# Three waits of TensorE moved behind a quarter of segment sums, and ScalarE's exponentials moved ahead of the third quarter's evictions, in a fused graph attention, mixer and FFN kernel

## The chip, the cores and the metric

The kernel runs on one core of one Trainium2 chip. The metric is the device time in microseconds of one execution; three timed runs of the kernel before are given below.

## The reference, cut to what matters

The input has 6250 nodes of 256 features and 100000 edges sorted by destination. A layer norm feeds two branches: a graph attention (GNN) over the edges and a row-wise "mix" branch. Their sum with the input goes through a second layer norm and an FFN for the top half of the rows.

```python
scores = leaky_relu(s_src[src] + s_dst[dst], negative_slope=0.2)
m = segment_max(scores, dst)
e = exp(scores - m[dst])
denom = segment_sum(e, dst)
msgs = hh[src] * (e / denom[dst])[:, :, None]
out = segment_sum(msgs, dst)
...
h = logmap0(proj(x)); h = conv1d(h, w_qkv); h = batchnorm(h)       # mix: one token per node
...
vk = einsum('ngdl,ngel->ngde', v, k); out = einsum('ngde,ngdl->ngdl', vk, q)
out = out / (sum(v, -1) + ATT_EPS); fx = proj(expmap0(conv1d(out, w_res) + b_res))
```

The norms in `proj` and `expmap0` are square roots of row sums of squares. In the kernel these are "the roots".

## The kernel before

The kernel has three parts: a prologue, the stage `edges_and_mix`, and the combination with the FFN. The change is in the second.

**Edges.** The edges lie in 50 steps of 16 tiles with 128 edges each. A turn `i` does four steps ("slots", `q` = 0 to 3), and there are 13 turns, the last with two steps. Turns 1 to 10 are a hardware loop on each engine, and turns 0, 11 and 12 are written out. For each tile of a step GpSimd gathers 128 rows of the table into a ring of four steps. VectorE adds the scores (L1520 to L1525), takes running maxima (L1531 to L1539), builds one-hot matrices `S` (L1548), and multiplies the rows by the weights (L1559). TensorE multiplies `S` by the rows (L1766, "the sums"), and ScalarE evicts each result to the ring (L1655). A tile's sums are one matmul, shown as two records. The results take turns on three PSUM banks, so the fourth sum of a quarter needs the first one evicted.

**The order inside a slot.** A slot has four quarters `p` = `k` = 0 to 3. In each, every engine does a piece of the mix branch and then a hook with a quarter of the step's edge work (four tiles). TensorE's hook of quarter 2 runs in this order: the four sums, the first eight one-hot products of the step after next (`dst_scores`, L1737), and the transposition of the next step's weights (`turn_weights`, L1753), which waits for ScalarE's exponentials. ScalarE's hook of quarter 2 runs the four evictions, then `weigh` (a copy of one column, L1640, and the exponential, L1641), and then `copy_weights` (L1648), which waits for the transposition and for VectorE's last messages with the old weights.

**The mix branch.** It works on blocks of 512 nodes, one per turn. In slot 0 TensorE brings in the next block (`pe_in`, L951) and ScalarE evicts it (`act_in`, L1088) and squares it (`act_square`, L1098). VectorE adds the squares (`add_square`, L1246). ScalarE takes the roots of the row sums (L1123, L1126), and VectorE works out the scale from them (`dve_scale`, from L1273). TensorE spreads the scale over a bank (`pe_spread`, L1000). In slot 3 ScalarE takes the second root (L1132).

**The banks of the row sums.** The three row sums (`sum_a`, `sum_b`, `sum_o`) and the one-hot products' results lie in the same PSUM bank `pb[4]`. TensorE therefore waits until the sums have been read before it writes the products: for the roots in slots 0 and 3, and for VectorE's copy (`read_s1`, L1251) in slot 2. These waits stand ahead of the four sums of quarter 2:

```python
if p == 2:
    self.root.wait(pe, i, 1)        # slot 0, end of pe_q0, ahead of hook(2)
```

Between a square root and an exponential ScalarE loads another function table. The profile shows this as a load at L1641 in slots 0 and 3.

Of the kernel before, what the change touches and what calls it, by code (L numbers as in the profile page):

```python
# [39 lines left out]
TA = -(-NS // 4)  # L40
# [578 lines left out]
class Mix:  # L619
# [255 lines left out]
    def pe_slot(self, pe, i, q, hook):  # L875

        for p in range(4):
            if q == 0:
                self.pe_q0(pe, i, p)
            elif q == 1 and p < 3:  # L880
                if self.more(i):
                    self.pe_in(pe, i + 1, 3 + p)
            elif q == 1:
                self.pe_last(pe, i, 0)
            elif q == 2:
                self.pe_q2(pe, i, p)
            else:
                if self.more(i):
                    self.pe_b(pe, i + 1, p)
                if p == 2:  # L890
                    self.root.wait(pe, i, 2)
            hook(p)

    def pe_row_sums(self, pe, i, q):
# [5 lines left out]
        elif q == 3:  # L900
            self.pe_sum_o(pe, i)

    def pe_q0(self, pe, i, p):

        if p == 0 and self.more(i):
            self.pe_turn(pe, i + 1)
        if p == 0:
            self.pe_key(pe, i, 3)
        elif p == 3:
            self.pe_spread(pe, i)  # L910
        if p and self.more(i):
            self.pe_in(pe, i + 1, p - 1)
        if p == 2:
            self.root.wait(pe, i, 1)

    def pe_q2(self, pe, i, p):

        if p != 1:
            self.pe_last(pe, i, (1, 1, 2, 3)[p])
        if p == 2 and self.more(i):  # L920
            self.s1_read.wait(pe, i + 1, 1)

    def pe_b(self, pe, b, p):

# [396 lines left out]
def edges_and_mix(nc, ctx, sem, L):  # L1321
# [7 lines left out]
    MIX = Mix(nc, sem, L)  # L1329
# [41 lines left out]
    def steps(i):  # L1371

        return range(4) if not isinstance(i, int) or i < TA - 1 else range(NS - 4 * (TA - 1))

    def all_turns(eng, body):
        body(0)
        with eng.Fori(1, TA - 2) as i:
            body(i)
        body(TA - 2)
        body(TA - 1)  # L1380

    def before_end(i, q, ahead):

        return not isinstance(i, int) or 4 * i + q + ahead < NS
# [4 lines left out]
    with nc.Block() as block:  # L1389
# [230 lines left out]
        @block.scalar  # L1620
        def _(s):
            act = nc.scalar.activation

            def extra_dst():

                for n in range(NX):
                    t = s.value_load(L["tau_i"][0:1, n:n + 1], min_val=0, max_val=NTL - 1)
                    s.dma_start(x_dst[n // NC][:, (n % NC) * P:(n % NC + 1) * P],
                                A["windows"][bass.ds(t, 1), :].to_broadcast([P, P])).then_inc(x_dst_in[n // NC], 16)

            def copy_scores(i, q):

                scT_ready.wait(s, i, q + 1)
                act(score[:, 1:P], scT[:, 1:P], ACT.Copy).then_inc(score_out.sem, 1)

            def weigh(i, q):

                shifted.wait(s, i, q + 1)
                first = isinstance(i, int) and i == 0 and q == 0
                act(hist[:, bass.ds(4 * i + q, 1)], top[:, 1:2] if first else top[:, 0:1], ACT.Copy).then_inc(hist_out.sem, 1)  # L1640
                act(w, w, ACT.Exp).then_inc(weighed.sem, 1)  # L1641

            def copy_weights(i, q):

                wT_ready.wait(s, i, q + 1)
                if not (isinstance(i, int) and i == 0 and q == 0):
                    msg_ready.wait(s, i, 4 * q)
                act(weight, wT, ACT.Copy).then_inc(w_copied.sem, 1)  # L1648

            def evict(i, q, k):  # L1650

                for e in range(4):
                    c = 4 * k + e
                    summed.wait(s, i, q * NC + c + 1)
                    act(rows[:, q, c, :].rearrange("p (h r) -> p h r", r=ROW)[:, :, 1:ROW],  # L1655
                        Z[z_of[q * NC + c]].rearrange("p (h r) -> p h r", h=H), ACT.Copy).then_inc(sum_out.sem, 1)

            MIX.act_start(s, extra_dst)
            MIX.act_rows(s, 0)
            MIX.act_turn(s, 0)  # L1660
            for n in range(QC):
                MIX.act_in(s, 0, n)
                MIX.act_square(s, 0, n)
            copy_scores(0, 0)
            weigh(0, 0)
            copy_weights(0, 0)
            MIX.act_rows(s, 1)
            for p in range(1, 4):
                MIX.act_b(s, 0, p)

            def store_sums(i, q):

                sum_out.wait(s, i, (q + 1) * NC)
                s.dma_start(sums_d[bass.ds((4 * i + q) * (P * NC), P * NC), :].rearrange("(r c) d -> r c d", c=NC),
                            rows[:, q, :, :]).then_inc(sums_stored[q].sem, 16)

            def body(i):
                for q in steps(i):
                    def hook(k):
                        if k == 1 and before_end(i, q, 1):  # L1680
                            copy_scores(i, q + 1)
                        evict(i, q, k)
                        if k == 2 and before_end(i, q, 1):
                            weigh(i, q + 1)
                            copy_weights(i, q + 1)
                        if k == 3:
                            store_sums(i, q)
                    MIX.act_slot(s, i, q, hook)
            all_turns(s, body)
            for q in (2, 3):  # L1690
                MIX.act_slot(s, TA - 1, q, lambda k: None)
            MIX.act_fx(s, TA - 1)
            s.wait_ge(MIX.fx_stored.sem, 16 * NB)
            s.wait_ge(MIX.fx_sq.sem, 4 * NB)
            s.wait_ge(end_chain, SHIFTED)
            act(ends_w[0:H], ends_w[0:H], ACT.Exp).then_inc(end_chain, 1)
            s.wait_ge(end_chain, SUMMED)
            act(end_sums.rearrange("p (h r) -> p h r", r=ROW)[:, :, 1:ROW],
                Z[0][0:2 * NC, :].rearrange("p (h r) -> p h r", h=H), ACT.Copy).then_inc(end_chain, 1)

        @block.tensor
        def _(pe):
# [39 lines left out]
            def turn_scores(i, q):  # L1742

                edge_ready.wait(pe, i, q + 1)
                if not (isinstance(i, int) and i == 0 and q == 0):
                    w_copied.wait(pe, i, q)
                nc.tensor.transpose(scT, edge, ident[:, :]).then_inc(scT_ready.sem, 1)

            def turn_weights(i, q):

                weighed.wait(pe, i, q + 1)
                score_out.wait(pe, i, q + 1)
                nc.tensor.transpose(wT, w, ident[:, :]).then_inc(wT_ready.sem, 1)  # L1753

            def sums(i, q, k):

                S_built.wait(pe, i, 4 * q + k + 1)
                msg_ready.wait(pe, i, 4 * q + k + 1)
                for e in range(4):
                    c = 4 * k + e  # L1760
                    n = q * NC + c
                    if z_of[n] in z_of[:n]:
                        sum_out.wait(pe, i, n - z_of[:n][::-1].index(z_of[n]))
                    else:
                        sum_out.wait_before(pe, i, 4 * NC - z_of[::-1].index(z_of[n]))
                    mm(Z[z_of[n]], S[:, k % 2, e, :],  # L1766
                       rows[:, q, c, :].rearrange("p (h r) -> p h r", r=ROW)[:, :, 1:ROW], start=True, stop=True)\
                        .then_inc(summed.sem, 1)
# [16 lines left out]
            def body(i):  # L1785
                for q in steps(i):
                    def hook(k):
                        if k == 1 and before_end(i, q, 1):
                            turn_scores(i, q + 1)
                        if k == 1:  # L1790
                            MIX.pe_row_sums(pe, i, q)
                        sums(i, q, k)
                        if k == 1 and before_end(i, q, 2):
                            node_tiles(i, q + 2)
                        if k > 1 and before_end(i, q, 2):
                            dst_scores(i, q + 2, *((0, 8), (8, NC))[k - 2])
                        if k == 2 and before_end(i, q, 1):
                            turn_weights(i, q + 1)
                    MIX.pe_slot(pe, i, q, hook)
            all_turns(pe, body)  # L1800
            for q in (2, 3):
                MIX.pe_slot(pe, TA - 1, q, lambda k: MIX.pe_row_sums(pe, TA - 1, q) if k == 1 else None)
            pe.wait_ge(end_chain, WEIGHED)
            nc.tensor.transpose(X[0:2 * NC, 0:H], ends_w[0:H], ident[0:H, 0:H]).then_inc(end_chain, 1)
            pe.wait_ge(end_chain, MESSAGES)
# [460 lines left out]
```

## Time and profile before

| quantity | value |
|---|---|
| timed runs | 2089.70, 2086.39, 2087.89 us; median 2087.89 |
| profiled execution | 2087.21 us, span 2085.5 us |
| busy TensorE / VectorE / ScalarE / GpSimd | 1535.9 / 1551.4 / 968.8 / 1033.0 us |
| share of the span | 74% / 74% / 46% / 50% |
| mean granted TensorE clock | 0.90 of full speed |

Busy time is the sum of an engine's instructions. No engine is near 100%, so waits set the time, and a share says little of what an edit is worth. The stage of the change runs from about 342 us to about 1580 us of the span.

### The profile page before, as it was taken

To read this page: it belongs to the slowest core of one execution; us is meant where nothing else is said; L and a number is where in the kernel's file an instruction comes from. 1 tells how busy PE (TensorE), PEld (TensorE's weight loads), DVE (VectorE), ACT (ScalarE), POOL (GpSimd) and SP (SyncE) were. 2 spreads that over 40 slices of the span, in tenths; PEclk is the share of its full clock that TensorE was granted. 3 is DMA by queue.
4 is the path that set the end of the run, shared out by engine and by line. 5 is a ranking of instruction groups with operands and counts; after the bars stand their busy time and mean duration, and the time that the engine had idled before them with its cause. 6 is when DMAs were issued, how large, how long until landed. Compare 5 with 4: busy or idle time off the path is not lost. (4 is left out here: it accounts for less than half of the span.)

```text
span 2085.5 us, 27858 instructions
## 1 busy us (share of the span) xinstructions
PE 1535.9 (74%) x6004; PEld 1023.4 (49%) x6005; DVE 1551.4 (74%) x2981; ACT 968.8 (46%) x2141; POOL 1033.0 (50%) x988
## 2 busy tenths in 40 slices
PE   1470865888787878787878878878871789899990
PEld 1360752555454545454545545555540456656570
DVE  5657742989696979787878787888984777777647
ACT  0230003565645565655555555557463455454540
POOL 1701515477767677676767676777702530000013
PEclk9995976999999999999999999999995899999995
DMA  8624712566666767666666666666724430111103
GB/s 226 107 101 141 173 34 80 176 213 226 207 224 205 240 197 240 202 218 202 229 201 228 213 232 212 214 220 219 255 117 159 127 95 30 60 38 53 45 0 126
DMA packets 152348, 338.14 MB, mean 162 GB/s; under 512 B 30100, under 2 KB 110388, under 8 KB 145856
## 3 DMA queue, kind: packets, MB, share of 16 engines
q0 software_dynamic: 42384, 121.60, 20.8%
q10 hardware_dynamic: 20976, 121.38, 16.0%
q1 hardware_dynamic: 88896, 94.27, 14.0%
q14 instruction: 76, 0.62, 0.1%
q8 instruction: 16, 0.26, 0.1%
HBM read 193.52 MB, written 142.83 MB: 161 GB/s over the span
## 5 line engine op out<-in xcount | busy, mean ns | idle before, releaser
L1462 POOL DMA_INDIRECT ring<-table_d,src_sb x800 | 864.6, 1081 | 354.3 <-issue 235.2
L1766 PE MATMUL bank<-ring,rS 128*128 128x264 f32 x1600 | 449.8, 424 | 125.6 <-DVE ring L1559 48.1
L1766 PEld LDWEIGHTS bank<-ring,rS 128*128 128x128 f32 x1600 | 310.0, 204 | 277.4 <-issue 157.7
L1655 ACT ACTIVATE ring<-bank 128x264 f32<-128x264 f32 x800 | 300.4, 391 | 190.2 <-PE bank L1766 166.8
L1559 DVE TENSOR_TENSOR ring<-ring,rS 128x1056 f32<-128x1056 f32 x200 | 251.1, 1255 | 1.4 <-ACT rS L1648 1.4
L2180 PE MATMUL bank<-ring,sde 128*128 128x256 f32 x800 | 189.9, 398 | 28.4 <-ACT sde L2127 28.4
L1924 POOL TENSOR_TENSOR ring<-ring,rS 128x1024 f32 (+2 forms) x13 | 44.3, 3404 | 311.2 <-ACT ring L2135 303.4
L2180 PEld LDWEIGHTS bank<-ring,sde 128*128 128x128 f32 x800 | 158.2, 200 | 61.7 <-issue 31.9
L1296 DVE RECIPROCAL r<-r 128x256 f32<-128x256 f32 x104 | 181.9, 1749 | 2.3
L2169 PE MATMUL bank<-sde,ring 128*128 128x512 f32 (+1 forms) x416 | 176.6, 583 | 0.7 <-ACT sde L2120 0.7
L1246 DVE TENSOR_TENSOR r<-r 128x512 f32<-128x512 f32 x169 | 116.9, 692 | 78.7 <-ACT r L1143 31.2
L951 PE MATMUL bank<-r,rS 128*128 128x512 f32 x312 | 160.8, 644 | 1.0 <-ACT r L1079 0.7
L1548 DVE TENSOR_TENSOR rS<-iota_f,rank 128x512 f32<-128x512 f32 x200 | 137.8, 689 | 30.8 <-PE bank L1766 16.6
L2169 PEld LDWEIGHTS bank<-sde,ring 128*128 128x128 f32 x416 | 79.9, 192 | 90.2 <-issue 87.3
L1737 PE MATMUL bank<-sd_nodes,rS 128*128 x800 | 113.4, 182 | 9.7 <-DVE rS L1512 1.1
L1010 PE MATMUL bank<-rS,r 128*128 128x256 f32 x416 | 104.8, 396 | 5.1 <-DVE r L1300 5.0
L1737 PEld LDWEIGHTS bank<-sd_nodes,rS 128*128 128x128 bf16 x800 | 72.4, 97 | 66.1 <-issue 3.8
L1088 ACT ACTIVATE r<-bank,rS 128x512 f32<-128x512 f32 x78 | 60.8, 779 | 93.1 <-PE bank L951 89.4
L2135 ACT ACTIVATE ring<-bank 128x256 f32 (+1 forms) x50 | 19.2, 383 | 163.7 <-PE bank L2180 163.7
L951 PEld LDWEIGHTS bank<-r,rS 128*128 128x128 f32 x312 | 61.7, 204 | 57.7 <-issue 53.2
L962 PE MATMUL bank<-r,rS 128*128 128x512 f32 x156 | 78.6, 615 | 14.7 <-ACT r L1114 14.7
L1010 PEld LDWEIGHTS bank<-rS,r 128*128 128x128 f32 x416 | 79.6, 199 | 18.8 <-DVE r L1300 6.7
(387 smaller groups left out, 2329.4 us busy)
## 6 DMA issues: line engine op xcount, KB each, us to landing
sums_d<-ring ACTq DMA_DIRECT2D x50, 2176.0 KB, 8.4
rS<-rel_dst_d SPq DMA_DIRECT2D x50, 512.0 KB, 4.0
ring<-table_d,src_sb POOLq DMA_INDIRECT x800
table_d<-ring SPq DMA_DIRECT2D x13, 544.0 KB, 3.0
xn_d<-r SPq DMA_DIRECT2D x1, 6656.0 KB
r<-xn_d SPq DMA_DIRECT2D x13, 512.0 KB, 9.3
fx_d<-r ACTq DMA_DIRECT2D x13, 512.0 KB, 7.8
rS<-xn_d SPq DMA_DIRECT2D x12, 512.0 KB, 3.8
```

What stands on the lines that cost most here:

```text
L951: ins = self.nc.tensor.matmul(self.bank(n), self.wq[:, k, n * P:(n + 1) * P], self.hT[:, k, :], start=k == 0, stop=k == 1)
L1010: ins = self.nc.tensor.matmul(self.pb[1 + j // 2][:, (j % 2) * D:(j % 2 + 1) * D], self.ob[:, m, j * P:(j + 1) * P], self.wres[:, m, :], s ...
L1246: self.nc.vector.tensor_tensor(self.sq_sum, self.sq_sum, self.sq[:, m % 2, :], ALU.add).then_inc(added.sem, 1)
L1296: ch.do(self.nc.vector.reciprocal(half, half))
L1462: g_.indirect_dma_start(out=rows[:, q, c, :], out_offset=None, in_=L["table_d"], in_offset=bass.IndirectOffsetOnAxis(ap=src_sb[:, t:t + 1] ...
L1548: vec.tensor_tensor(S[:, u, :, :], iota_f[:, :].unsqueeze(1).to_broadcast([P, 4, P]), rank[:, bass.ds(i * 4 * NC + 4 * k, 4)].unsqueeze(2) ...
L1559: vec.tensor_tensor(m, m, weight[:, 4 * k * H:4 * (k + 1) * H].unsqueeze(2).to_broadcast([P, 4 * H, HD + 1]), ALU.mult).then_inc(msg_ready ...
L1655: act(rows[:, q, c, :].rearrange("p (h r) -> p h r", r=ROW)[:, :, 1:ROW], Z[z_of[q * NC + c]].rearrange("p (h r) -> p h r", h=H), ACT.Copy ...
L1737: ins = mm(X[:, e * 3 * H:(e + 1) * 3 * H], st[:, e, :], L["sd_nodes"][:, bass.ds(nts[e], 1), :], start=True, stop=True)
L1766: mm(Z[z_of[n]], S[:, k % 2, e, :], rows[:, q, c, :].rearrange("p (h r) -> p h r", r=ROW)[:, :, 1:ROW], start=True, stop=True)\
L2169: ins = mm(h_bank[m % 4][:, 0:w], w1[:, k, m * P:(m + 1) * P], xT[:, k, 0:w], start=k == 0, stop=k == 1)
L2180: ins = mm(pb[4 + j % 2][:, 0:D], h1[:, m, j * P:(j + 1) * P], w2[:, m, :], start=m == 0, stop=m == HC - 1)
```

## The change

In TensorE's queue the three waits that stood ahead of the sums of quarter 2 now stand behind them, directly ahead of the one-hot products. In ScalarE's queue the column copy and the exponential of quarter 2 now stand ahead of its four evictions; the copy of the transposed weights stays behind them. No instruction is added or removed.

```diff
             else:
                 if self.more(i):
                     self.pe_b(pe, i + 1, p)
-                if p == 2:
-                    self.root.wait(pe, i, 2)
             hook(p)
...
+    def pe_sums_read(self, pe, i, q):
+
+        if q == 0:
+            self.root.wait(pe, i, 1)
+        elif q == 2 and self.more(i):
+            self.s1_read.wait(pe, i + 1, 1)
+        elif q == 3:
+            self.root.wait(pe, i, 2)
...
         if p and self.more(i):
             self.pe_in(pe, i + 1, p - 1)
-        if p == 2:
-            self.root.wait(pe, i, 1)
...
             self.pe_last(pe, i, (1, 1, 2, 3)[p])
-        if p == 2 and self.more(i):
-            self.s1_read.wait(pe, i + 1, 1)
...
                         if k == 1 and before_end(i, q, 1):
                             copy_scores(i, q + 1)
+                        if k == 2 and before_end(i, q, 1):
+                            weigh(i, q + 1)
                         evict(i, q, k)
                         if k == 2 and before_end(i, q, 1):
-                            weigh(i, q + 1)
                             copy_weights(i, q + 1)
...
                         sums(i, q, k)
+                        if k == 2:
+                            MIX.pe_sums_read(pe, i, q)
```

The two last slots of the mix branch, which have no edge work, get the waits in the same place.

## Rows read from the trace of the kernel before

**Rows 1.** Busy by stretch, a turn: PE, PEld, DVE, ACT, POOL, PEclk, DMA share, GB/s

```profile
866.70:965.70 99.00, 79.31 (x310) 51.42 (x310) 79.81 (x130) 55.67 (x137) 69.57 (x65) 0.93 0.66 216
```

**Rows 2.** Waits of VectorE from 440 to 1485 us: total, times, longest

```profile
DVE rS L1273 <- ACT rS L1126: 53.6, 11, 6.1
```

**Rows 3.** Instructions in time, VectorE: first use of the roots, turns 1, 2, 3, 5

```profile
469.69 0.19 DVE L1273 TENSOR_SCALAR rS<-rS 128x8 f32<-128x8 f32 x1 [1.53 <-ACT rS L1126]
...
569.27 0.17 DVE L1273 TENSOR_SCALAR rS<-rS 128x8 f32<-128x8 f32 x1 [3.94 <-ACT rS L1126]
...
669.49 0.17 DVE L1273 TENSOR_SCALAR rS<-rS 128x8 f32<-128x8 f32 x1 [6.02 <-ACT rS L1126]
...
867.46 0.17 DVE L1273 TENSOR_SCALAR rS<-rS 128x8 f32<-128x8 f32 x1 [6.02 <-ACT rS L1126]
```

**Rows 4.** Instructions in time, TensorE, turn 5, slot 0: quarters 2 and 3

```profile
867.76 2.04 PE L1766 MATMUL bank<-ring,rS 128*128 128x264 f32 x8 [1.68 <-ACT rS L1126]
869.64 1.20 PE L1737 MATMUL bank<-sd_nodes,rS 128*128 x8
872.00 0.33 PE L1753 MATMUL bank<-ident,rS 128*128 128x128 f32 x1 [1.16 <-ACT rS L1641]
872.16 1.03 PE L1000 MATMUL bank<-r,ones 128*128 128x512 f32 x2
```

**Rows 5.** Instructions in time, ScalarE, the same stretch

```profile
867.31 0.79 ACT L1088 ACTIVATE r<-bank,rS 128x512 f32<-128x512 f32 x1
868.50 1.73 ACT L1655 ACTIVATE ring<-bank 128x264 f32<-128x264 f32 x4 [0.40 <-PE bank L1766]
870.12 0.19 ACT L1640 ACTIVATE rS<-rS 128x1 f32 x1
870.34 1.28 ACT L1641 ACT_TABLE_LOAD   x1
871.63 0.31 ACT L1641 ACTIVATE rS<-rS 128x128 f32<-128x128 f32 x1
...
874.96 0.78 ACT L1088 ACTIVATE r<-bank,rS 128x512 f32<-128x512 f32 x1 [1.71 <-PE bank L951]
```

**Rows 6.** TensorE and ScalarE where a fourth sum waits for an eviction

```profile
822.36 0.71 PE L1766 MATMUL bank<-ring,rS 128*128 128x264 f32 x2 [0.36 <-ACT ring L1655]
822.91 1.23 PE L1737 MATMUL bank<-sd_nodes,rS 128*128 x8
...
821.93 0.94 ACT L1655 ACTIVATE ring<-bank 128x264 f32<-128x264 f32 x3
```

**Rows 7.** Granted clock by stretch: after quarter 2 (turns 1, 5), and around 857

```profile
474.90:478.30 3.40, 3.40 (x6) 1.32 (x5) 3.06 (x5) 0.77 (x2) 2.79 (x3) 0.50 0.62 187
...
870.90:874.30 3.40, 2.31 (x6) 1.14 (x7) 3.07 (x5) 1.82 (x4) 2.88 (x2) 1.00 0.75 226
...
857.20:864.00 6.80, 6.80 (x20) 4.93 (x19) 2.46 (x5) 2.00 (x5) 5.28 (x6) 0.50 0.33 92
```

**Rows 8.** Instructions in time around the slow clock: TensorE turn 5, ScalarE turn 1

```profile
855.80 0.71 PE L1766 MATMUL bank<-ring,rS 128*128 128x264 f32 x2 [3.92 <-ACT ring L1655]
...
478.88 0.78 ACT L1088 ACTIVATE r<-bank,rS 128x512 f32<-128x512 f32 x1 [3.20 <-PE bank L951]
```

**Rows 9.** Instructions in time, VectorE: adding the third square, turns 1 and 2

```profile
482.48 0.69 DVE L1246 TENSOR_TENSOR r<-r 128x512 f32<-128x512 f32 x1 [1.17 <-ACT r L1098]
...
582.04 0.69 DVE L1246 TENSOR_TENSOR r<-r 128x512 f32<-128x512 f32 x1 [1.47 <-ACT r L1098]
```

**Rows 10.** Instructions in time, turn 4, slot 3, quarter 2: TensorE, then ScalarE

```profile
837.26 1.94 PE L1766 MATMUL bank<-ring,rS 128*128 128x264 f32 x8
839.04 1.27 PE L1737 MATMUL bank<-sd_nodes,rS 128*128 x8
841.40 0.33 PE L1753 MATMUL bank<-ident,rS 128*128 128x128 f32 x1 [1.09 <-ACT rS L1641]
...
837.12 0.62 ACT L1114 ACTIVATE r<-bank 128x512 f32<-128x512 f32 x1
```

**Rows 11.** Instructions in time, ScalarE, turn 5, slot 1: the weights' copy

```profile
895.21 0.28 ACT L1648 ACTIVATE rS<-bank 128x128 f32<-128x128 f32 x1 [3.21 <-DVE ring L1559]
```

More of the change, by code:

```diff
@@ L1801, in _ @@
             for q in (2, 3):
-                MIX.pe_slot(pe, TA - 1, q, lambda k: MIX.pe_row_sums(pe, TA - 1, q) if k == 1 else None)
+                MIX.pe_slot(pe, TA - 1, q, lambda k: MIX.pe_row_sums(pe, TA - 1, q) if k == 1 else
+                            MIX.pe_sums_read(pe, TA - 1, q) if k == 2 else None)
             pe.wait_ge(end_chain, WEIGHED)
```

## The prediction

> **What bounds the kernel now.** I read the busy times of one turn first. Of 99.00 us TensorE works 79.31, VectorE 79.81, GpSimd 69.57 and ScalarE 55.67 [rows 1]: nobody is full, so waits decide. Next I read the waits of VectorE, the busiest. The longest is the one for the roots of slot 0, 53.6 us in 11 turns [rows 2], in turn 5 6.02 us, up to 867.46 [rows 3]. Then I read the instructions of quarter 2 in time. The reader is to see that in turn 5 TensorE stands still twice close together: 1.68 us ahead of the sums, for the same roots, and 1.16 us ahead of the weights' transposition, for the exponential [rows 4]. Both stops are what the change touches. Last, I read the granted clock by stretch: it goes down to half (1.2 GHz) and back within a turn [rows 7].
>
> VectorE sets the pace from its roots on. The evidence is in turns 1 and 2, where the sole wait in this part, for a square that ScalarE had late, is 1.17 and 1.47 us [rows 9], and where the turns are longer. From first use of the roots to the next it is 99.58 us (569.27 - 469.69) and 100.22 (669.49 - 569.27), against 98.99 ((867.46 - 669.49) / 2) afterwards [rows 3].
>
> **The waits for the roots.** Slot 0 is the only one where the moved wait stops TensorE. In slot 3 no idle time stands ahead of the sums [rows 10]. In slot 0 they start 1.68 us earlier, at 866.08, and three of the four need no eviction that is outstanding. Eight records take 869.64 - 867.76 = 1.88 us [rows 4], so three sums end near 867.5.
>
> **The exponential ahead of the evictions, slot 0.** ScalarE's eviction of the mix branch (0.79 us) starts at 867.31, and an instruction can start 0.11 before the end of the one ahead (870.12 against 868.50 + 1.73) [rows 5]. So the column copy starts at 867.99, the table load 0.22 later, and the exponential 1.29 after that, at 869.50 [rows 5]. The first eviction may follow about 0.15 later (my choice between 0, if they overlap, and the exponential's 0.31), at 869.65, where it was 868.50. The fourth sum is queued behind it, since it needs that bank. It starts 0.43 after that eviction starts (822.36 - 821.93) [rows 6], at 870.08. So TensorE has one hole from 867.5 to 870.08, 2.6 us, instead of two with sums between. The one-hot products follow 0.55 later (822.91 - 822.36) [rows 6], at 870.63, and end 1.2 later [rows 4]. The transposition comes at 871.83 instead of 872.00. At full clock the change is worth 0.17 us to TensorE, and the spread of the scale and the next block's product follow as before. VectorE, which waits for neither here, gets 0.
>
> The Trainium skill (ScalarE: Activation LUTs, "What ACT_TABLE_LOAD costs") counts a drain of about 1.38 us beside the load's 1.28. The trace shows 1.28 and the exponential directly after it [rows 5]. By the page the hole would be some 1.4 us longer; I go by the row.
>
> **The same move in slots 1, 2 and 3.** In slot 3 there is a table load too. ScalarE is free about 0.5 us after 837.12 [rows 10]. By the steps above, from 837.6 the exponential starts at 839.1, the first eviction at 839.25, the fourth sum at 839.7 and the products at 840.2 (before: 839.04 [rows 10]). The transposition comes at 841.4 again. The 1.09 us stop for the exponential [rows 10] turns into a stop for the bank: 0, give or take 0.2. In slots 1 and 2 no table is loaded, and ScalarE holds its evictions back until VectorE's shifted scores are there. I bound that between 0 and 1.1 us by the trace's nearest like delay (869.65 - 868.50), and take 0.5. It is hidden: the copy of the weights waits 3.21 us for VectorE's messages anyway [rows 11]. Were that cover gone, it would cost up to 0.5 x 25 = 12 us.
>
> **The clock.** The larger question is what TensorE's clock does after the hole. A stop of 3.92 us in turn 5 was followed by a granted clock of 0.50 [rows 7, 8]. In turn 5 the two short stops of slot 0 with the sums between them left the clock at 1.00 behind them; in turn 1 the same pattern was followed by 0.50 [rows 7]. The change takes the sums out from between the stops. What is left from 867.5 to about 872 is one sum and eight products that stream few columns. I take it that the clock now falls in every turn.
>
> The price comes from turn 1. There the eviction of the block after the spread started 478.88 - 469.69 = 9.19 us after VectorE's first use of the roots [rows 3, 8], in turn 5 874.96 - 867.46 = 7.50 [rows 3, 5], so 1.69 later. Of it VectorE waited 1.17 [rows 9], and 0.52 was slack. The turns' lengths say what is left at the end: 99.58 - 98.99 = 0.6 and 100.22 - 98.99 = 1.2 us [rows 3]. In the changed kernel the hole is in one piece and the fall comes earlier, so that all of the spread and the block's product may lie in it: from 872.16 to the eviction at 874.96 [rows 4, 5], 2.8 us that would be 5.6, less 0.52 slack and 0.17 gained: 2.1 us more at the most from these two, 3.3 with the one-hot products' 1.2 us doubled too. The lower bound is 0. I take 1.2, the upper of the two measured turns, because the fall comes earlier but part of the loss was taken back there. It strikes the ten turns 3 to 12, which lack it so far; turns 0 to 2 (turn 0 taken as like 1 and 2) get 0.3 more each.
>
> The Trainium skill (TensorE: Matmul & The Clock Gate, "Loop structure matters more than you think") says that waits between bursts of matmuls cost the array its full clock; rows 7 and 8 agree for the 3.92 us stop. By it alone the gain of the earlier start would turn into a loss.
>
> **The sum**: 10 x 1.2 + 3 x 0.3 = 12.9 us, on the profiled execution's 2087.21 (span 2085.5 and 1.7 around it): 2100.1. That execution is 0.7 below the median of the three runs, less than their spread of 3.3. Forecast: 2100.
>
> **Rivals.**
> *No change.* The clock holds, or VectorE's wait is taken back within the turn. For it: turn 5 kept 1.00 after its two stops, and a hole of 2.6 us is shorter than 3.92. Against: turn 1. Then 13 x (0 +- 0.2): 2087, give or take 4.
> *Faster, by the transposition in slot 3.* If the fourth sum doesn't wait for the late first eviction (a bank free earlier, or the copy starting before the eviction ahead of it is done), TensorE reaches the transposition at 839.04 + 1.2 = 840.3 instead of 841.40 [rows 10], and ScalarE's copy and the next mix eviction follow: 1.1 x 13 = 14 us, 2073. It decides from the point where the first eviction starts ahead of about 838.4. Against: the table load alone keeps ScalarE until 839.1.
> *Faster, since TensorE's 1.68 us were on the path.* 1.68 x 13 = 22 us, 2065. For it: the wait is real. Against: the next thing that VectorE takes from TensorE is the spread, and that came from the transposition, not from the sums.
> *Half done.* That the waits in slots 2 and 3 move changes nothing, as they were already fulfilled; this costs and gives 0 and lies in every case.
> *More than one turn's fall.* The held-back evictions in slot 1 lower the clock there too, and two falls per turn at 1.2 cost 25 us: 2112.
>
> **Chances.** One fall per turn, 2100: 0.52, with its own range from 2093 (2087 + 10 x 0.6) to 2111 (2087 + 10 x 2.1 + 3 x 0.9). Two falls: 0.10. No change: 0.24. Slot 3 faster: 0.10; the 1.68 us: 0.04. What a measurement tells from no change is 0.2%, 4.2 us. Faster 0.14, same 0.24, slower 0.62. The range holds all but the faster cases and the far end of two falls: 2085 to 2117.
>
> **What would show it.** Right: three sums of slot 0 start at the root's wait minus 1.7 us; a stop of about 2.6 us ahead of the fourth, released by an eviction; a granted clock of 0.50 behind it in turns where it was 1.00; VectorE's wait for the third square in every turn at 1 to 2 us; turns of 100 us or more. Wrong: the clock at 1.00 there, turns of 99.0, or a transposition in slot 3 that comes sooner. It would be wrong by size if the turns settle at another length than this wait suggests, since turns 3 to 5 keep so even a beat.

## The result, and the profile after

The changed kernel takes 2106.7 us (median of four runs, 2106.0 to 2107.4), the kernel before 2088.8 beside it (2086.4 to 2093.3). The ratio is 1.0091 with a 95% interval of 1.0075 to 1.0107: 0.9% slower. The forecast was 2100 with 0.62 for slower. The profiled execution has a span of 2105.7 us, 20.2 more than before, and a mean granted clock of 0.891.

The first view is the page's busy times. Its columns are busy time, share of the span and count of each engine.

```profile
span 2105.7 us, 27851 instructions
PE 1561.7 (74%) x6004; PEld 1026.1 (49%) x6005; DVE 1552.0 (74%) x2981; ACT 956.2 (45%) x2141; POOL 1028.0 (49%) x988
```

VectorE has the work it had (1552.0 against 1551.4). The page counts 27851 instructions where it counted 27858 before, but the counts of these five rows are the same. TensorE is busy 25.8 us longer with the same 6004 records: the same products took longer.

TensorE in slot 0 of turn 4, in order of time (it answers to [rows 4]):

```profile
766.78 1.50 PE L1770 MATMUL bank<-ring,rS 128*128 128x264 f32 x6
771.00 0.71 PE L1770 MATMUL bank<-ring,rS 128*128 128x264 f32 x2 [2.73 <-ACT ring L1658]
771.55 1.46 PE L1741 MATMUL bank<-sd_nodes,rS 128*128 x8
772.94 0.45 PE L1757 MATMUL bank<-ident,rS 128*128 128x128 f32 x1
773.18 1.94 PE L1003 MATMUL bank<-r,ones 128*128 128x512 f32 x2
774.91 3.62 PE L954 MATMUL bank<-r,rS 128*128 128x512 f32 x4
```

Three sums (six records) run at once. The fourth stands still 2.73 us for an eviction (L1658). The spread (L1003) then takes 1.94 us against 1.03 [rows 4], and the next block's product (L954) 3.62 us against 1.88 in turn 5 of the kernel before:

```profile
873.04 1.88 PE L951 MATMUL bank<-r,rS 128*128 128x512 f32 x4
```

ScalarE in the same stretch (it answers to [rows 5]):

```profile
768.83 0.22 ACT L1643 ACTIVATE rS<-rS 128x1 f32 x1
769.07 1.28 ACT L1644 ACT_TABLE_LOAD   x1
770.36 0.31 ACT L1644 ACTIVATE rS<-rS 128x128 f32<-128x128 f32 x1
770.58 0.93 ACT L1658 ACTIVATE ring<-bank 128x264 f32<-128x264 f32 x3
...
778.57 0.78 ACT L1091 ACTIVATE r<-bank,rS 128x512 f32<-128x512 f32 x1 [4.27 <-PE bank L954]
```

The granted clock behind the hole and at two later places of turn 4 (it answers to [rows 7]; the clock is the third number from the right, before the share of the DMA engines and the GB/s):

```profile
772.00:778.80 6.80, 6.74 (x15) 3.19 (x15) 6.43 (x9) 1.17 (x4) 5.28 (x6) 0.50 0.57 175
...
833.50:836.90 3.40, 3.28 (x8) 2.57 (x9) 3.33 (x6) 1.30 (x5) 2.79 (x3) 0.50 0.76 257
```

Where before the clock stood at 1.00, it is 0.50 for 6.8 us, and again for 3.4 us in slot 3. Behind slot 0 it fell so in each of turns 0 to 11, for 3.4 or for 6.8 us. The waits of VectorE from 440 to 1485 us, in total, times and longest (the second and the fourth answer to [rows 2]):

```profile
DVE rS L1551 <- PE bank L1770: 25.7, 20, 2.7
DVE rS L1276 <- ACT rS L1129: 25.1, 8, 3.6
...
DVE r L1249 <- ACT r L1101: 19.1, 11, 2.7
DVE rS L1310 <- ACT rS L1135: 12.9, 11, 2.2
DVE rS L1276 <- issue: 10.6, 3, 3.5
```

The wait for the roots stands in two lines here, since three of its cases are put down as "issue": together 35.7 us, where it was 53.6 [rows 2]. The first line was 16.6 us before. The growth lies ahead of the wait for the roots, and the line is as long (26.2 and 25.2 us) in two runs below that lose nothing, with ScalarE's order alone and with the hole filled. So it isn't what costs.

The wait for the third square (L1249) is now there in all 11 turns. It was 5.5 us in five cases in the whole trace of before.

VectorE's first use of the roots in turns 3, 4, 5, 6, 9, 10, 11 and 12 of the changed kernel (they answer to [rows 3]):

```profile
669.17 0.21 DVE L1276 TENSOR_SCALAR rS<-rS 128x8 f32<-128x8 f32 x1 [3.57 <-ACT rS L1129]
...
768.32 0.37 DVE L1276 TENSOR_SCALAR rS<-rS 128x8 f32<-128x8 f32 x1 [3.55 <-issue]
...
870.57 0.22 DVE L1276 TENSOR_SCALAR rS<-rS 128x8 f32<-128x8 f32 x1 [3.57 <-ACT rS L1129]
...
969.71 0.38 DVE L1276 TENSOR_SCALAR rS<-rS 128x8 f32<-128x8 f32 x1 [3.54 <-issue]
...
1273.34 0.24 DVE L1276 TENSOR_SCALAR rS<-rS 128x8 f32<-128x8 f32 x1 [3.57 <-ACT rS L1129]
...
1372.51 0.40 DVE L1276 TENSOR_SCALAR rS<-rS 128x8 f32<-128x8 f32 x1 [3.52 <-issue]
...
1468.27 0.17 DVE L1276 TENSOR_SCALAR rS<-rS 128x8 f32<-128x8 f32 x1 [2.27 <-ACT rS L1129]
...
1559.01 0.17 DVE L1276 TENSOR_SCALAR rS<-rS 128x8 f32<-128x8 f32 x1 [1.78 <-ACT rS L1129]
```

The same of the kernel before, turns 9 to 12:

```profile
1263.41 0.17 DVE L1273 TENSOR_SCALAR rS<-rS 128x8 f32<-128x8 f32 x1 [6.02 <-ACT rS L1126]
...
1358.98 0.30 DVE L1273 TENSOR_SCALAR rS<-rS 128x8 f32<-128x8 f32 x1 [3.57 <-ACT rS L1126]
...
1450.63 0.17 DVE L1273 TENSOR_SCALAR rS<-rS 128x8 f32<-128x8 f32 x1 [2.28 <-ACT rS L1126]
...
1538.75 0.17 DVE L1273 TENSOR_SCALAR rS<-rS 128x8 f32<-128x8 f32 x1 [1.97 <-ACT rS L1126]
```

Turns of the changed kernel alternate: 99.15 us (768.32 - 669.17), 102.25 (870.57 - 768.32), 99.14 (969.71 - 870.57), and so on, against an even 99.0 before. From turn 3 to turn 9 that is 604.17 us (1273.34 - 669.17) against 593.92 (1263.41 - 669.49), 10.2 more. The last three are 99.17, 95.76 and 90.74, against 95.57, 91.65 and 88.12, 10.3 more. Together that is 20.6 us, and the spans differ by 20.2: outside of turns 3 to 12 nothing is left to explain.

### The profile page after: what moved, and what is told of

Its sections match the earlier page's. It is cut to its first block and busy times, and to the rows that moved or that the text cites. A ratio compares the mean times of both kernels' runs of the same rounds, so it can differ in the third digit from the quotient of the medians.

```text
span 2105.7 us, 27851 instructions
## 1 busy us (share of the span) xinstructions
PE 1561.7 (74%) x6004; PEld 1026.1 (49%) x6005; DVE 1552.0 (74%) x2981; ACT 956.2 (45%) x2141; POOL 1028.0 (49%) x988
## 5 line engine op out<-in xcount | busy, mean ns | idle before, releaser
L1770 PE MATMUL bank<-ring,rS 128*128 128x264 f32 x1600 | 458.0, 424 | 150.5 <-ACT ring L1658 94.9
L1658 ACT ACTIVATE ring<-bank 128x264 f32<-128x264 f32 x800 | 290.0, 391 | 131.1 <-PE bank L1770 115.4
L1249 DVE TENSOR_TENSOR r<-r 128x512 f32<-128x512 f32 x169 | 116.9, 692 | 93.6 <-ACT r L1146 31.3
L954 PE MATMUL bank<-r,rS 128*128 128x512 f32 x312 | 176.0, 696 | 0.8 <-ACT r L1082 0.7
L1741 PE MATMUL bank<-sd_nodes,rS 128*128 x800 | 119.8, 183 | 10.5 <-DVE rS L1515 1.1
L954 PEld LDWEIGHTS bank<-r,rS 128*128 128x128 f32 x312 | 69.3, 228 | 71.5 <-issue 66.4
L965 PE MATMUL bank<-r,rS 128*128 128x512 f32 x156 | 79.2, 619 | 14.6 <-ACT r L1117 14.6
```

What stands on the lines that cost most here:

```text
L954: ins = self.nc.tensor.matmul(self.bank(n), self.wq[:, k, n * P:(n + 1) * P], self.hT[:, k, :], start=k == 0, stop=k == 1)
L1249: self.nc.vector.tensor_tensor(self.sq_sum, self.sq_sum, self.sq[:, m % 2, :], ALU.add).then_inc(added.sem, 1)
L1741: ins = mm(X[:, e * 3 * H:(e + 1) * 3 * H], st[:, e, :], L["sd_nodes"][:, bass.ds(nts[e], 1), :], start=True, stop=True)
L1770: mm(Z[z_of[n]], S[:, k % 2, e, :], rows[:, q, c, :].rearrange("p (h r) -> p h r", r=ROW)[:, :, 1:ROW], start=True, stop=True)\
```

## Experiments

The changed kernel made two edits. The first four runs take them apart. The kernel before had a median of 2088.4 to 2089.2 us beside each group of runs. The ratios are not quotients of the two medians; the two ways differ by up to 0.1%. A trace is that of a single execution, and some kernels scatter by 10 us and more, so its own time is given where it lies far from the median.

**TensorE's waits alone** (the edit is against the changed kernel).

```diff
+                        evict(i, q, k)
                         if k == 2 and before_end(i, q, 1):
                             weigh(i, q + 1)
-                        evict(i, q, k)
-                        if k == 2 and before_end(i, q, 1):
                             copy_weights(i, q + 1)
```

> Only TensorE's three waits are moved; ScalarE keeps its old order. Clock theory: in slot 0 the four sums run from 866.1 to about 868, the products follow at once, and TensorE then stands still until the exponential is done, about 2.4 us in one piece, ahead of the transposition at about 871.5. That is as long a stretch with little in it as in the changed kernel, so the clock falls behind it in every turn here too: 2095 to 2105 us, and VectorE waits 1 us or more for the third square. Rival (it is the held-back evictions that cost): nothing is held back here, so the time is that of before, 2087 give or take 4, with turns of 99.0 us.

Measured: 2091.9 us, ratio 1.0017 (1.0004 to 1.0030). The forecast of 2095 to 2105 missed. In the trace (an execution of 2087.8 us) the clock does fall behind slot 0, for 3.4 us in turn 0 and in each of turns 2 to 11, as this stretch of turn 5 shows:

```profile
868.40:871.80 3.40, 3.40 (x5) 1.35 (x4) 3.07 (x6) 0.80 (x2) 2.79 (x3) 0.50 0.56 184
```

But the turn is 98.96 us long (962.60 - 863.64):

```profile
DVE rS L1276 <- ACT rS L1129: 4.1, 1, 4.1
...
DVE r L1249 <- ACT r L1101: 0.8, 1, 0.8
```

These are VectorE's waits in that turn: 0.8 us for the third square, and 4.1 for the roots where before had 6.0 [rows 3]. The later start ate into a wait that VectorE had anyway. So a fall in slot 0 isn't dear by itself. What it costs depends on how long it lasts and on what follows.

**ScalarE's order alone** (the same block as in the change, TensorE's waits as before).

> Only ScalarE's exponentials are moved ahead of the evictions; TensorE's waits stay. Clock theory: in slot 0 the first three sums stay between two stops (1.68 us for the roots and about 1 us for the bank), the clock stays at 1.00 behind them, and the time is that of before, 2087 give or take 4. Rival (the held-back evictions cost): all of the loss is here, 2100 to 2107.

Measured: 2091.9 us, ratio 1.0007 (0.9996 to 1.0017). The median is 0.9 us above the forecast's upper end, but the ratio can't be told from no change, as the clock theory has it. The slots 1 to 3, whose evictions are held back here just as in the changed kernel, cost nothing. TensorE in slot 0 of turn 5, and the clock behind it and behind slot 0 of turn 6:

```profile
865.77 1.60 PE L1767 MATMUL bank<-ring,rS 128*128 128x264 f32 x6 [1.71 <-ACT rS L1126]
868.13 0.71 PE L1767 MATMUL bank<-ring,rS 128*128 128x264 f32 x2 [0.76 <-ACT ring L1655]
```

```profile
868.10:875.00 6.90, 6.80 (x29) 4.02 (x29) 6.22 (x9) 3.66 (x10) 5.68 (x5) 1.00 0.55 166
...
968.80:972.20 3.40, 3.40 (x6) 1.67 (x7) 3.07 (x6) 0.80 (x2) 2.79 (x3) 0.50 0.61 216
```

Two stops of 1.71 and 0.76 us with three sums between them leave the clock at 1.00 in turn 5 and in seven more. That isn't certain: in turn 6 nearly the same stops (1.68 and 0.79 us) are followed by 0.50 for 3.4 us, and turns 0, 1 and 11 have such a fall too. Neither edit alone makes the loss; it needs both.

**The changed kernel, with the exponential of slot 0 behind the evictions, and the opposite.**

```diff
-                        if k == 2 and before_end(i, q, 1):
+                        if k == 2 and q > 0 and before_end(i, q, 1):       # the other run: q == 0
                             weigh(i, q + 1)
                         evict(i, q, k)
                         if k == 2 and before_end(i, q, 1):
+                            if q == 0:                                     # the other run: q > 0
+                                weigh(i, q + 1)
                             copy_weights(i, q + 1)
```

> The changed kernel, but slot 0 has its exponential behind the evictions again. Clock theory: slot 0 is as in the run with the waits moved alone, so the time is the same as there within 4 us, 2095 to 2105. Rival (held-back evictions in slots 1 to 3 cost): as slow as the changed kernel, 2103 to 2110, while the run with the waits alone is at 2087.

Measured: 2089.5 us, ratio 0.9997 (0.9986 to 1.0009). The forecast of the same time as with the waits alone, within 4 us, held; its figures missed as they did there.

> The changed kernel, but slots 1 to 3 have their exponentials behind the evictions again. Clock theory: the hole of 2.6 us in slot 0 is the same as in the changed kernel, so 2103 to 2110. Rival (slots 1 to 3 cost): 2087 to 2092.

Measured: 2104.8 us, ratio 1.0069 (1.0042 to 1.0096). The loss lies in slot 0. The six executions lie between 2096.4 and 2116.4 us, and the trace is of the slowest, in which each of turns 3 to 9 is 102.4 us, so it shows more than the median's loss. In turn 5 (975.72 - 873.32 from first use of the roots to the next), the stop of 2.73 us is followed by the long fall:

```profile
876.00 0.80 PE L1772 MATMUL bank<-ring,rS 128*128 128x264 f32 x2 [2.73 <-ACT ring L1658]
```

```profile
876.50:883.30 6.80, 6.74 (x16) 3.11 (x15) 6.43 (x9) 1.19 (x4) 5.40 (x5) 0.50 0.63 180
```

**Is it the clock, or the late evictions?** In slot 0 the two come together. The next runs keep ScalarE's queue and give TensorE work to do in its hole. The results of this work go to columns of a bank that nothing reads.

```diff
+            def fill(n):
+                for _ in range(n):
+                    mm(Y[:, 2 * P:4 * P], ident[:, :], MIX.wq[:, 0, 0:2 * P], start=True, stop=True)
...
                     n = q * NC + c
+                    if k == 2 and q == 0 and e == 3:
+                        score_out.wait(pe, i, q + 1)
+                        fill(5)
```

> The changed kernel with five extra products of 128x256 on TensorE in slot 0, quarter 2, ahead of the fourth sum (about 2.1 us of a hole of 2.6; results go to a part of a bank that nothing reads). ScalarE's queue is that of the changed kernel. Clock theory: the clock stays at 1.00 behind the hole, VectorE's wait for the third square goes to 0, and the time is 2087 give or take 5, though TensorE does more. Rival (the late evictions themselves cost): 2103 or more.

Measured: 2084.6 us, ratio 0.9986 (0.9977 to 0.9994): the whole loss is gone, and 4 us more. TensorE in turn 5, and the clock from 860 to 878 us:

```profile
859.48 1.50 PE L1777 MATMUL bank<-ring,rS 128*128 128x264 f32 x6
860.82 2.32 PE L1761 MATMUL bank<-rS,ident 128*128 128x256 f32 x10
863.71 0.71 PE L1777 MATMUL bank<-ring,rS 128*128 128x264 f32 x2 [0.57 <-ACT ring L1658]
```

```profile
860.00:878.00 18.00, 16.97 (x68) 10.31 (x67) 15.23 (x31) 11.66 (x30) 9.75 (x9) 1.00 0.67 224
```

The first eviction behind the exponential starts 2.25 us after VectorE's first use of the roots (863.28 - 861.03), as late as in the changed kernel (770.58 - 768.32 = 2.26), and the fourth sum still waits for it and starts 2.68 us after that use in both. The clock falls behind slot 0 in none of the turns. With the clock at 1.00 the late evictions cost nothing.

**The same five products in the kernel before**, at the same place, as the control.

> The kernel before with the five extra products in slot 0, quarter 2, ahead of the fourth sum, where it has no hole: what the extra products themselves do. They put 2.1 us of work ahead of the one-hot products and the transposition, of which 1.2 fills the stop for the exponential, so the spread comes 0.9 later, within slack of 0.5 by about 0.4: 13 x 0.4 = 5 us slower, 2090 to 2096. A rival, that products keep the clock up and so gain wherever they stand, gives under 2083.

Measured: 2114.4 us, ratio 1.0129 (1.0105 to 1.0153). The forecast of 2090 to 2096 was missed by 18 us. I had left out that before the exponential is queued behind the fourth eviction, and this behind the fourth sum. TensorE in turn 5 of its trace (2109.1 us), and the clock after:

```profile
873.08 2.32 PE L1757 MATMUL bank<-rS,ident 128*128 128x256 f32 x10
...
878.04 0.33 PE L1753 MATMUL bank<-ident,rS 128*128 128x128 f32 x1 [2.00 <-ACT rS L1641]
```

```profile
879.40:882.80 3.40, 3.40 (x6) 1.52 (x5) 3.37 (x5) 0.39 (x1) 2.67 (x3) 0.50 0.57 175
```

The products delay the exponential and so make a stop of 2.00 us (before: 1.16 [rows 4]) right behind the one-hot products, and in turn 5 the clock falls behind it. In turn 4 the same stop of 2.00 us is followed by 1.00. Of the looped turns 3 to 9 those with the fall (5, 7 and 9) are 102.3 us long, and those without it 99.0 to 99.1, as in the kernel before. So extra products don't help as such, and here too the time goes with the fall. They helped in the changed kernel since they lay in its hole.

**The other falls.** In each of turns 3 to 9 the kernel before has two falls, one at the loop start behind a stop of 3.92 us [rows 7, 8] and one in slot 2 behind a stop of 3.41 us. Each was filled the same way (seven and six products).

```diff
+                    if k == 0 and q == 0 and not isinstance(i, int) and e == 3:
+                        w_copied.wait(pe, i, q)
+                        fill(7)
...
+                        if k == 1 and q == 2:                              # the other run
+                            w_copied.wait(pe, i, q)
+                            fill(6)
```

> The kernel before with seven such products in slot 0, quarter 0, of the ten looped turns, ahead of the fourth sum, where TensorE stands still 3.92 us for ScalarE. Clock theory: the fall behind it (857 to 864 us in turn 5), which doubles the next block's first product, the row sums and four sums (8.1 us of work where 4.7 would do) ahead of the roots, is gone, and VectorE's wait for the roots of 6.0 us shrinks by about 3: turns of 96 us, 2055 to 2070. Rival (a turn keeps its 99.0 us, because other falls appear when it gets shorter): 2080 to 2090.

Measured: 2071.0 us, ratio 0.9914 (0.9899 to 0.9929), just beyond the forecast's upper end, and the lowest median of all kernels here. The trace is of the fastest of its six executions (2063.4 us). In it turns 2 to 9 are 95.7 to 95.8 us, but for turn 6 with 98.0, where two new falls of 3.4 us stand later in the turn, as the rival has it for all. VectorE's wait for the roots in turn 5 is 3.57 us in place of 6.02 [rows 3], and the clock from the loop start to the roots is at 1.00:

```profile
854.67 0.30 DVE L1273 TENSOR_SCALAR rS<-rS 128x8 f32<-128x8 f32 x1 [3.57 <-ACT rS L1126]
```

```profile
846.00:856.00 10.00, 7.97 (x32) 5.20 (x33) 4.15 (x11) 7.34 (x20) 6.61 (x7) 1.00 0.47 139
```

> The kernel before with six such products in slot 2, quarter 1, ahead of the scores' transposition, where TensorE stands still 3.41 us for VectorE. Clock theory: the fall behind it (806 to 813 in turn 5) is gone, but VectorE does not wait for TensorE there, so 2087 give or take 5. Rival (every fall costs): 13 x 1 us or more less, under 2075.

Measured: 2089.1 us, ratio 1.0000 (0.9989 to 1.0010), within the forecast. But the fall isn't gone, though I had expected that. In turn 4 stops of 0.86 and 1.19 us are left, and the fall behind them is 3.4 us long instead of 6.8:

```profile
808.40:811.80 3.40, 3.33 (x8) 2.61 (x9) 3.37 (x5) 1.07 (x3) 2.63 (x3) 0.50 0.51 164
```

So the run shows that half of that fall is worth nothing. What the whole is worth was not shown by this run alone. That it would be nothing fits with the waits of the kernel before: VectorE's only direct waits for TensorE from 440 to 1485 us (L1548, 16.6 us in all) lie elsewhere in the turn.

**Fillings put together.** Three runs tried whether the edits add up: the changed kernel with all three fillings, with the two in slot 0, and the waits alone with the loop start filled.

> The changed kernel with extra products in all three holes (slot 0 quarter 2, slot 0 quarter 0 of the looped turns, slot 2 quarter 1). Clock theory: hardly any fall is left between 350 and 1550 us, and the time is that of the kernel before with the loop start filled, within 5 us, 2055 to 2070. Rival (late evictions cost): slower than that one by 12 us or more.

> The changed kernel with extra products in slot 0 only: five in quarter 2 and seven in quarter 0 of the looped turns. Clock theory: the gain of the filled loop start (18 us beside the kernel before) adds to that of the changed kernel filled in quarter 2 (4 us): 2062 to 2072. Rival (slots 1 to 3 lose by the held-back evictions once the turn is short): 2074 or more, as with three fillings.

> TensorE's three waits moved, ScalarE's order that of before, and seven extra products at the loop start. Clock theory: the waits alone gained nothing and brought a short fall in slot 0, whose loss was taken back where VectorE waits for the roots. With the loop start filled that wait is shorter, but still there, so the time is that of the kernel before with the loop start filled, 2068 to 2076. Rival (the short fall now shows): 2078 to 2088.

Measured, in this order: 2074.0 us, ratio 0.9931 (0.9914 to 0.9949); 2073.2 us, 0.9923 (0.9910 to 0.9936); 2077.3 us, 0.9945 (0.9932 to 0.9958). The first two are above their forecasts by 4 and 1 us. The gains don't add up: none is faster than the kernel before with the loop start filled, though the intervals of the first two overlap with its own. In the third, both forecasts missed. It is slower than the filled kernel before (0.9945 against 0.9914), and its trace suggests why the waits alone are dear now. It is of the slowest of six executions (2086.1 us), so how often this happens in the others is not shown. In turn 5, and in each of turns 4 to 10, the fall behind slot 0 has become the long one:

```profile
862.90:869.70 6.80, 5.95 (x9) 2.76 (x10) 6.37 (x9) 1.89 (x5) 5.49 (x5) 0.50 0.56 172
```

## Why the prediction was right, step by step

**The three sums ahead of the roots**: right. They start at 766.78, 1.54 us ahead of VectorE's first use of the roots, where they started 0.30 behind it [rows 3, 4].

**The hole**: right. The fourth sum starts 2.68 us after that first use (771.00 - 768.32), forecast 2.62 (870.08 - 867.46). ScalarE's first eviction starts 0.22 us after the exponential (770.58 - 770.36), where I took 0.15. The drain that the Trainium skill counts (ScalarE: Activation LUTs, "What ACT_TABLE_LOAD costs") isn't seen here either: the exponential starts 1.29 us behind the load's start (770.36 - 769.07).

**Slot 3, "0, give or take 0.2"**: close. The exponential's stop did turn into a stop for the bank. In turn 4 the transposition comes at 845.60, 5.39 us behind the start of the block's product at 840.21 ahead of the sums; before it was 841.40 - 836.30 = 5.10. That is 0.3 us later (the same in turn 5), which the run with ScalarE's order alone shows to be of no weight.

**Slots 1 and 2**: right, shown by the same run.

**The clock falls in every turn**: right in the changed kernel, and shown to be the cause by the filled hole (2084.6). It fell behind slot 0 in each of turns 0 to 11.

**The price of 1.2 us for each of ten turns** was mis-sized. From turn 3 to 12 the loss is 20.6 us (1559.01 - 669.17 against 1538.75 - 669.49), so 2.3 us for each of the nine turns between. The two turns of before from which I took it had a short fall (3.4 us) behind slot 0. In the changed kernel every second turn and the last two have a long one (6.8 us). Then the spread, the block's product and the sums all run at 1.2 GHz: the block's eviction comes 10.25 us behind the roots (778.57 - 768.32) and not 9.19 as in turn 1 of before [rows 3, 8], and the wait for the third square is 2.4 us. I had named 2.1 as the most from these two. Every second turn also has a further fall in slot 3, where VectorE waits 2.2 us for the second root instead of 0.6. In the short turns, as in the run with the waits alone, the loss is taken back almost whole by a shorter wait for the roots (3.57 instead of 6.02 [rows 3]), and the turn is 99.1 us. The long turns end with a wait of 3.57 us too, so no more is taken back of their larger loss. The even price was wrong twice: next to nothing in one turn and 3.2 us in the other. That the sum still came near the measured time is in part luck, as it stands for the mean of two kinds of turns neither of which loses 1.2 us; with the change in slot 0 alone, an execution in which the turns were 102.4 us took 2116.4 us.

Two smaller terms were off as well. Turn 12 doesn't lack the fall in the kernel before: its clock was already at 0.50 from 1539.9 to 1546.6 us, right behind the roots at 1538.75. And the 0.3 us more for each of turns 0 to 2 did not show: from the first use of the roots in turn 0 to that in turn 3 it is 291.24 us against 291.16.

Half of the loss lies in the last three turns, 3.6, 4.1 and 2.6 us, which I had not told from the others. In the kernel before the clock stood at 1.00 ahead of the roots of turn 10, the last in the loop, and behind slot 0 of turns 10 and 11. In the changed kernel, at these three places:

```profile
1362.60:1366.00 3.40, 3.40 (x5) 1.74 (x6) 1.86 (x2) 0.80 (x3) 2.58 (x3) 0.51 0.20 55
1376.20:1383.00 6.80, 6.76 (x15) 3.23 (x15) 6.43 (x9) 1.17 (x4) 5.28 (x6) 0.50 0.59 176
1471.80:1478.60 6.80, 6.76 (x15) 3.21 (x15) 6.70 (x8) 1.32 (x4) 5.28 (x6) 0.50 0.59 178
```

**The signs.** Of those named for being right, two held only in part: VectorE's wait for the third square was 1.0 to 2.7 us and not 1 to 2, and of turns 3 to 9 only every second was over 100 us.

**The turns' even beat**, named as what might make the size wrong, did so: turns settle at 99.0, at 102.4, or alternate between near these two; with the loop start filled, at 95.8. That turns keep such lengths over many repetitions was seen in most runs; in the changed kernel with two or three fillings they varied from 96.5 to 101.3. Why these lengths, and why the waits alone and the changed kernel settle differently, wasn't tried by itself and stays open.

**The rivals.** No change: fell. The transposition of slot 3 sooner: it didn't come sooner, as the table load holds the first eviction back. The 1.68 us on the path: fell with the waits alone at 1.0017. Two falls a turn: in part, since the long turns have one more, but in slot 3. It isn't due to held-back evictions, since the waits alone with the loop start filled, which hold none back, show it too in turns 4 to 10.

## What to carry to other kernels

Moving a wait later lets an engine start sooner, but it may push two short stops together into one; ask what the engine's clock did behind its stops, and don't take the work between them for worthless. Price a fall by what is queued behind it and whether another wait takes it back, not by its length alone. Where a stop ahead of a critical stretch can't be removed, a few idle products in it may pay (here 0.9% at the loop start), but only if nothing that the next engine needs is queued behind them: five such products cost 1.3% in slot 0 of the kernel before, where there was no such hole.

## What the runs showed of the hardware that was not expected

The same stop in the same kernel is followed by a fall in one turn and not in another: the two stops of slot 0 before had 0.50 behind them in turn 1 and 1.00 in turn 5 [rows 7]. The falls were 3.4 or 6.8 us long at most places of the looped turns. A single stop of 2.73 us was followed by a fall in each of turns 0 to 11 (changed kernel). One of 2.00 us behind the one-hot products was so in turn 5 and not in turn 4 (the control). The length of a stop didn't set the length of the fall either: at the loop start one of 3.92 us was followed by 6.8 us at 0.50 in the kernel before [rows 7, 8], and one of 4.51 us by 3.4 us in turn 5 of the changed kernel. A fall behind such stops agrees with the Trainium skill (TensorE: Matmul & The Clock Gate, "Loop structure matters more than you think") only in kind: its example is a wait of 8 us.
